# Attention over image quarters: second block's row maxima moved into the first block's steps, denominators taken apart from the weighting

### What does this kernel compute?

```python
def _L3_conv_ref(x, w1, b1, w2, b2, w3, b3):     # x here: _gn(x), (2, 32, 64, 64)
    N = Hh * Ww                                  # 4096
    xf = x.reshape(Bb, Cc, N)
    f1 = jnp.einsum('oc,bcn->bon', w1, xf) + b1[None, :, None]
    f2 = jnp.einsum('oc,bcn->bon', w2, xf) + b2[None, :, None]
    f3 = jnp.einsum('oc,bcn->bon', w3, xf) + b3[None, :, None]
    A = jax.nn.softmax(jnp.einsum('bcn,bcm->bnm', f1, f2), axis=-1)
    out = jnp.einsum('bcm,bnm->bcn', f3, A) + xf
    return out.reshape(Bb, Cc, Hh, Ww)
...
x = x + _L3_conv_ref(_gn(x), ...)
```

### What does the change do?

Only the first 8 rounds stay. The second block's maxima are taken in 16 half rounds of two row groups, each a 128x1024 maximum from one pair of banks (4 and 5), issued between the first block's score matmuls, which use the other two row groups. Score pairs of the first block have two pairs of PSUM banks in place of three. The values become 32 columns wide, in the four column groups. The denominators of the first block, and of the last step of the second, come from matmuls with a 32-column matrix of ones; in the other seven steps of the second block VectorE adds up the probabilities, and one set of ones matmuls sums them at the end. The reciprocal is taken of 64x256 instead of 32x512.

```diff
-ROUNDS = KEY_STEPS * 2
+ROUNDS = SUBQ * 2
-PROB_SLOTS, SCORE_PAIRS = 4, 3
+PROB_SLOTS, SCORE_PAIRS = 4, (2, 3)
+HALF_ROUNDS = [(0, 1), (0, 0), (0, 0)] + [(a, gp) for a in range(1, KEY_STEPS) for gp in (1, 0)][:-1]
+BY_VECTOR = ((), tuple(range(KEY_STEPS - 1)))
...
+            def largest_of_half(h):
+
+                t, half, gp = half_round(h)
+                v.wait_ge(half_scored, h + 1)
+                at = 2 * half + gp
+                v.reduce_max(maxes[:, t, at:at + 1], psum[:, ROUND_BANK:ROUND_BANK + 2, :], AXIS_XY).then_inc(half_maxed, 1)
...
+            def add_probs(a):
...
+                v.wait_ge(probs_ready, 2 * a + 2)
+                k = BY_VECTOR[j].index(u)
+                if k < 2:
+                    v.tensor_tensor(prob_sums[:, k, :], first, second, ALU.add).then_inc(probs_added, 1)
+                else:
+                    v.wait_ge(probs_added, added_through(a) - 1)
+                    v.tensor_tensor(prob_sums[:, 0, :], prob_sums[:, 0, :], first, ALU.add)
+                    v.tensor_tensor(prob_sums[:, 1, :], prob_sums[:, 1, :], second, ALU.add).then_inc(probs_added, 1)
...
             for i in range(ROUNDS):
                 largest(i)
-                if i == ROUNDS // 2 - 1:
-                    negated(0)
+            negated(0)
+            for h in range(2 * ROUNDS):
+                largest_of_half(h)
             negated(1)
-            for j in range(QBLOCKS):
-                divide_sums(j)
+            for a in range(QBLOCKS * KEY_STEPS):
+                add_probs(a)
+                if a == KEY_STEPS + 2:
+                    divide_sums(0)
+            divide_sums(1)
...
             for a in range(QBLOCKS * KEY_STEPS):
+                if a == KEY_STEPS:
+                    maxima_rows(1)
                 for i in range(2):
                     exponentials(2 * a + i)
-                if a == 1:
-                    maxima_rows(1)
...
+            def score_half_round(h):
+
+                t, half, gp = half_round(h)
+                wait(pe, half_maxed, h)
+                for k in range(2):
+                    g = 2 * gp + k
+                    last = pe.matmul(psum[:, ROUND_BANK + k, :], q_packed[QUARTER[g], P * t:P * t + P],
+                                     k_packed[QUARTER[g], BLK * half:BLK * half + BLK], start=True, stop=True)
+                last.then_inc(half_scored, 1)
...
+                if j == 0:
+                    wait(pe, probs_ready, pair - 1)
+                else:
+                    pe.wait_ge(probs_ready, 2 * KEY_STEPS if u == 0 else pair - 2)
...
             def weigh(a):
...
-                for g in (0, 2, 1, 3):
-                    half = slice(2 * C * (g // 2), 2 * C * (g // 2 + 1))
-                    last = pe.matmul(psum[half, WEIGHTED_BANK, :], f3[:, KEY_STEPS * g + u, :],
-                                     probs[:, (2 * a + g // 2) % PROB_SLOTS, BLK * (g % 2):BLK * (g % 2 + 1)],
-                                     start=u == 0 and g % 2 == 0, stop=u == KEY_STEPS - 1 and g % 2 == 1)
+                for g in range(QUARTERS):
+                    last = pe.matmul(psum[QUARTER[g], WEIGHTED_BANK, :], f3[:, KEY_STEPS * g + u, :], of_probs(a, g),
+                                     start=u == 0, stop=u == KEY_STEPS - 1)
+                if u in BY_VECTOR[j]:
+                    last.then_inc(summed, 1)
+
+            def sum_probs(a):
...
+                for g in range(QUARTERS):
+                    last = pe.matmul(psum[QUARTER[g], SUM_BANK_3, :], ones_32[:, :], of_probs(a, g),
+                                     start=len([w for w in range(u) if w not in BY_VECTOR[j]]) == 0, stop=j == 0 and u == KEY_STEPS - 1)
                 last.then_inc(summed, 1)
...
             for i in range(ROUNDS):
-                if i == ROUNDS // 2 + 1:
-                    turn_maxima(0)
                 score_round(i)
-            pe.wait_ge(ones_set, 2)
-            for a in range(QBLOCKS * KEY_STEPS):
-                score(a)
-                if a == 1:
-                    turn_maxima(1)
+            turn_maxima(0)
+            h = 0
+            for a in range(KEY_STEPS):
+                score(a, 0)
+                score_half_round(h)
                 if a:
                     weigh(a - 1)
+                score(a, 1)
+                if a < KEY_STEPS - 1:
+                    score_half_round(h + 1)
+                if a == 0:
+                    score_half_round(h + 2)
+                h = sum(s <= a for s, _ in HALF_ROUNDS)
+                if a:
+                    sum_probs(a - 1)
+            turn_maxima(1)
+            for a in range(KEY_STEPS, 2 * KEY_STEPS):
+                for i in range(2):
+                    score(a, i)
+                weigh(a - 1)
+                sum_probs(a - 1)
                 if a == KEY_STEPS + 2:
                     add_groups(0)
-            weigh(QBLOCKS * KEY_STEPS - 1)
+            weigh(2 * KEY_STEPS - 1)
+            sum_probs(2 * KEY_STEPS - 1)
+            spread_sums()
             add_groups(1)
```

More of the change, by code:

```diff
@@ L139, in build @@
         nm_rows = y_all[:, 3 * QLEN:3 * QLEN + QLEN // 2].bitcast(BF16)
+        at = 3 * QLEN + QLEN // 2
+        prob_sums = y_all[:, at:at + 2 * QLEN].rearrange("p (u n) -> p u n", u=2)
         nm_parts = hat_x_odd[:, 0:QLEN // 2].bitcast(BF16).rearrange("p (t n) -> p t n", t=KEY_STEPS)
         ones_h = hat_x_odd[:, QLEN // 2:QLEN // 2 + P // 2].bitcast(BF16)
-        stack_64 = hat_x_odd[:, QLEN // 2 + P // 2:QLEN // 2 + P // 2 + 2 * C]
+        ones_32 = hat_x_odd[:, QLEN // 2 + P // 2:QLEN // 2 + P // 2 + C]
         residual = xs[0:C, QLEN:2 * QLEN]
         flat_quads = quads[:, :, :].rearrange("p b n -> p (b n)")
-        values = QUARTERS * KEY_STEPS * 2 * C
-        f3 = flat_quads[:, 0:values].rearrange("p (t c) -> p t c", c=2 * C)
+        values = QUARTERS * KEY_STEPS * C
+        f3 = flat_quads[:, 0:values].rearrange("p (t c) -> p t c", c=C)
         probs = flat_quads[:, values:values + PROB_SLOTS * QLEN].rearrange("p (u n) -> p u n", u=PROB_SLOTS)
-        att_parts = scratch[:, 0:2 * BLK].rearrange("p (j n) -> p j n", j=QBLOCKS)
-        att_inverse, att_quotient = (scratch[0:C, 4 * BLK + BLK * k:4 * BLK + BLK * (k + 1)] for k in range(2))
+        att_parts = scratch[:, 0:4 * BLK].rearrange("p (j n) -> p j n", j=QBLOCKS)
+        att_inverse = scratch[2 * C:4 * C, 4 * BLK:4 * BLK + BLK // 2]
+        att_quotient = scratch[0:C, 5 * BLK:6 * BLK]
         conv_rep = sb("conv_rep", [P, TAPS, C])
@@ L196, in build @@
         value_bias = sb("value_bias", [C, 2])
-        maxes = sb("maxes", [P, KEY_STEPS, 2])
+        maxes = sb("maxes", [P, KEY_STEPS, 4])
         neg_max = sb("neg_max", [P, 3, SUBQ])
@@ L339, in build @@
         VALUE_BANKS, PICK_BANKS = (6, 7), (4, 5)
-        WEIGHTED_BANK, SPARE_BANK = 6, 7
+        ROUND_BANK, WEIGHTED_BANK, SUM_BANK_3 = 4, 6, 7
+        NM_BANKS = (SUM_BANK_3, ROUND_BANK)
         TOP = H // 2 + 2
@@ L375, in score_banks, with half_round, added_through @@
         def score_banks(pair):
-            return 2 * (pair % SCORE_PAIRS)
+            j, q = divmod(pair, 2 * KEY_STEPS)
+            return 2 * (q % SCORE_PAIRS[j])
+        def half_round(h):
+            a, gp = HALF_ROUNDS[h]
+            k = sum(other == gp for _, other in HALF_ROUNDS[:h])
+            return SUBQ + k // 2, k % 2, gp
+        def added_through(a):
+            return sum(KEY_STEPS * j + u <= a for j in range(QBLOCKS) for u in BY_VECTOR[j])
         QUADS_ON_SCALAR = ((0, 2), (1, 2), (2, 2), (3, 2), (0, 3), (1, 3))
@@ L605, in _ @@
             const(pool.memset(ones_h[:, :], 1.0))
-            for h in range(2):
-                const(pool.tensor_copy(stack_64[2 * C * h:2 * C * (h + 1), :], ident[2 * C * h:2 * C * (h + 1), 2 * C * h:2 * C * (h + 1)]))
-            pool.sem_inc(ones_set, 1)
+            const(pool.memset(ones_32[:, :], 1.0), ones_set)
             for r in range(QUARTERS):
@@ L654, in _ @@
                 pool.wait_ge(outs_read, TILES)
-            const(pool.memset(f3[:, :, C:2 * C], 1.0), ones_set)
         @block.vector
@@ L1165, in largest @@
                 v.reduce_max(maxes[:, t, half:half + 1], psum[:, 4 * half:4 * half + 4, :], AXIS_XY).then_inc(maxed, 1)
+            def largest_of_half(h):
[3 more added lines that the diff above has]
+                v.reduce_max(maxes[:, t, at:at + 1], psum[:, ROUND_BANK:ROUND_BANK + 2, :], AXIS_XY).then_inc(half_maxed, 1)
             def negated(j):
-                v.wait_ge(maxed, ROUNDS // 2 * (j + 1))
+                if j == 0:
+                    v.wait_ge(maxed, ROUNDS)
+                else:
+                    v.wait_ge(half_maxed, 2 * ROUNDS)
                 here = slice(SUBQ * j, SUBQ * (j + 1))
@@ L1187, in negated @@
                 v.tensor_tensor(to_groups(2), of_groups(2), to_groups(1), ALU.subtract).then_inc(nm_ready, 1)
+            def add_probs(a):
+                j, u = divmod(a, KEY_STEPS)
+                if u not in BY_VECTOR[j]:
```

(75 more changed lines are left out.)

14 lines of the change are left out of this document (7 added, 7 removed).

### What did one profiled run look like?

How to read it: one execution, slowest core, us unless ns; L and a number is a source line. 1 busy time by engine, 2 the same in 40 slices (tenths; PEclk the granted TensorE clock), 3 DMA queues, 4 the chain that set the end, 5 groups by cost and what they waited for, 6 DMA issues and landing times.

```text
span 558.6 us, 7213 instructions; the slowest of 8 cores (546.6 to 558.6 us)
## 1 busy us (share of the span) xinstructions
PE 447.5 (80%) x2632; PEld 253.5 (45%) x2632; DVE 388.5 (70%) x718; ACT 322.9 (58%) x396; POOL 58.3 (10%) x80
## 2 busy tenths in 40 slices
PE   0893879999999999363658888898989586589994
PEld 0253668888888888220514333333333231122221
DVE  5936569999999999788637566657665559960033
ACT  2757367666766676257475868787777030035661
POOL 7999000000000000000500000000000000000000
PEclk9998789999999999756785999999999988859998
DMA  4215753453656640000001000000000000000000
GB/s 85 59 42 94 126 138 86 123 133 97 137 107 112 142 98 2 2 0 1 14 13 26 2 1 1 0 0 2 1 1 0 2 4 0 1 0 1 2 5 5
DMA packets 25790, 23.22 MB, mean 42 GB/s; under 512 B 4616, under 2 KB 24912, under 8 KB 25616
## 3 DMA queue, kind: packets, MB, share of 16 engines
q1 hardware_dynamic: 25744, 22.65, 18.9%
HBM read 20.74 MB, written 1.18 MB: 39 GB/s over the span
## 4 chain that ended last, share of the span: by engine, by line
PE 62%; DVE 20%; ACT 7%; issue 6%; DMA 4%; SPq 2%; DVEq 0%; ACTq 0%
PE psum L1568 22%; PE psum L1673 8%; DVE maxes L1165 6%; PE psum L1683 5%; PE psum L1838 5%; PE psum L1579 3%; DMA products_or_attention<-positions 3%; PE psum L1826 3%; PE psum L1663 3%; PE psum L1526 2%; DVE tile_data L991 2%; PE psum L1591 2%; ACT and_products_or_weighted L1392 2%; SPq L416 1%; DVE quads L364 1%
## 5 line engine op out<-in xcount | busy, mean ns | idle before, releaser
L1673 PE MATMUL psum<-e_rows_or_l_or_quad_rows,products_or_attention 126*128 126x320 f32 (+1 forms) x256 | 85.0, 454 | 9.4 <-DVE tile_data L991 4.5
L1568 PE MATMUL psum<-e_rows_or_l_or_quad_rows 128*128 128x256 f32 x288 | 69.4, 399 | 13.4 <-ACT e_rows_or_l_or_quad_rows L1279 9.5
L1673 PEld LDWEIGHTS psum<-e_rows_or_l_or_quad_rows,products_or_attention 126*128 126x128 f32 x256 | 45.1, 198 | 52.5 <-issue 23.7
L1568 PE MATMUL psum<-e_rows_or_l_or_quad_rows,hat_x_odd_or_band_images 128*128 128x256 f32 x288 | 68.8, 385 | 0.0
L1568 PEld LDWEIGHTS psum<-e_rows_or_l_or_quad_rows 128*128 128x128 f32 x288 | 56.7, 201 | 21.6 <-issue 9.7
L774 DVE TENSOR_TENSOR and_products_or_weighted<-psum,tile_data 128x384 f32<-128x384 f32 x96 | 52.2, 543 | 14.4 <-PE psum L1568 14.1
L1568 PEld LDWEIGHTS psum<-e_rows_or_l_or_quad_rows,hat_x_odd_or_band_images 128*128 128x128 f32 x288 | 52.4, 190 | 8.8 <-issue 3.0
L1392 ACT ACTIVATE e_rows_or_l_or_quad_rows<-psum 128x1024 f32<-128x1024 f32 (+1 forms) x40 | 37.2, 931 | 32.5 <-PE psum L1664 25.0
L991 DVE SCALAR_TENSOR_TENSOR tile_data<-and_products_or_weighted,psum 128x320 f32<-128x320 f32 x64 | 30.3, 485 | 32.8 <-PE psum L1673 32.2
L1456 ACT ACTIVATE quads<-psum 128x1024 f32<-128x1024 f32 x32 | 31.1, 1021 | 36.7 <-PE psum L1826 36.7
L774 DVE TENSOR_TENSOR products_or_attention<-psum,tile_data 128x384 f32<-128x384 f32 x96 | 52.0, 541 | 0.0
(11 more groups left out here) (225 smaller groups left out, 753.3 us busy)
## 6 DMA issues: line engine op xcount, KB each, us to landing
products_or_attention<-positions SPq DMA_DIRECT2D x30, 576.0 KB, 8.4
products_or_attention<-positions SPq DMA_DIRECT2D x4, 288.0 KB, 12.4
oth_or_stacked_positions<-in_x SPq DMA_DIRECT2D x4, 256.0 KB, 4.7
positions<-scratch SPq DMA_DIRECT2D x4, 256.0 KB, 2.1
oth_or_stacked_positions<-quads SPq DMA_DIRECT2D x16, 40.0 KB
x_own_packed<-in_x_packed SPq DMA_DIRECT2D x1, 512.0 KB, 4.3
off_w<-in_off_w SPq DMA_DIRECT2D x9, 3.4 KB, 3.7
conv_rep<-in_conv_w SPq DMA_DIRECT2D x4, 36.0 KB, 6.7
```

What stands on the lines that cost most here:

```text
L1568: last = pe.matmul(MIX[ky][:, PAIR_TAP * kx:PAIR_TAP * (kx + 1)], hat_x[n % 2][:, 3 * ky + kx, :], img_t[:, 2 * n + ky:2 * n + ky + ROWS4, ...
L1673: pe.matmul(psum[:, MIX_BANKS[at % MIX_DEPTH], 0:PATCH * k], patches[0:SOURCES, s, b, :], hats_u[half][0:SOURCES, b, :, :].rearrange("p k ...
```

### How long did it take before?

| | us |
|---|---|
| median of 3 runs | 563.28 (562.48 to 563.64) |
| the profiled execution's own time | 560.3 |
| its span, core 4 (the slowest) | 558.6 |
| spans of the other cores | 546.6 to 558.4 |

### What happened to the run time?

New time over old: 1.009, so slower.

The changed kernel takes 566.31 us (median, 564.29 to 568.21) against 561.25 us of the kernel before on the same chips: a ratio of 1.009, interval 1.0067 to 1.0114. It is slower, by 5 us; 556.2 us with 7 us gained had been forecast. One execution of each kernel was some per cent slower (577.13 us before; 594.03 us after, with the cores of one die at a mean granted clock of 0.85); it counts in the two medians, but not in the range and the ratio.

The account below looks back on a forecast made before the run. VectorE was taken to limit the rounds, TensorE the steps. Terms 15.5 - 13.8 + 4.5 - 2 + 1 = 5.2 us, plus 2 us for the clock, made about 7 us less: 556.2 us, range 550.5 to 560.5.

Parts of the forecast that it names:

- Eight rounds taken out: Front of the attention stage: first scores can follow at 479.0 us rather than 494.94 us, 15.5 us gained.
- a chain of 2.3 us twice a step: First block's steps: matmul, maximum and handover through one bank pair make 4.5 us against 3.07; 11.5 us lost over eight steps.
- Half clock, which cost the kernel before 3 us in its first two steps, avoided by denser work: Start of the steps: first scores ran at half clock, losing 3 us; denser work may avoid this, counted as 2 us.
- The second block 4.5 us shorter: Second block's eight steps: VectorE's additions set about 2.5 us a step, TensorE needing 2.2 us; 4.5 us gained.
- copying the maxima between the blocks: Between the two blocks: copying the second maxima costs 1 us.
- the division: Second block: the first block's division falls inside VectorE's adding and costs another 1 us.
- At the end 1 us saved: End: reciprocal over half the columns saves 1.7 us of 3.35; extra sums on TensorE give back 0.7 us.
- a way to a slower kernel: First block: matmuls do not overlap across row groups, steps about 6 us, 12 us more, 568 us; slower overall given 0.06.

### Why was the prediction wrong?

The forecast was 556.2 us, 7 us faster; the kernel came out 0.9% slower (566.31 us against 561.25). The main cause is that moving the second block's maxima into the first block's steps lengthened those steps by more than the eight rounds had cost: with the maxima put back ahead of the steps, and everything else of the change kept, the kernel took 559.18 us, 0.33% under the kernel before (interval down to 0.67% under, up to equal), and the attention stage (first maximum to last addition, mean of the eight cores) 94.2 us in place of 101.1. The first block went from 26.2 us to 47.9 us on the mean of the cores, while taking eight rounds out of the front gave back 15.3 us. About 6 us of the loss is half clock in the first two of the longer steps, as worked out below.

**Where the time in the first block went.** On the slowest cores of the two profiled executions the first block went from 27.8 us to 47.9 us, 20.1 us more. Eight steps at full clock, 4.91 us each in place of 3.07: 14.7 us. A third half round in the first step: 2.45 us. A longer handover between the blocks: 0.8 us. Those make 42.5 us (8 x 4.91 + 2.45 + 0.8), and the remaining 5.4 of the 47.9 us are half clock; the kernel before lost 3.2 us at the start of its steps on its slowest core (27.8 - 8 x 3.07).

**What makes a step 4.91 us.** The half rounds use the two row groups that a score pair leaves idle. But before the change none was idle: both score pairs stood together and all four groups streamed at once, in 0.97 us. Groups become idle only when the pairs are pulled apart, and then each pair costs nearly as much as both did. With the half rounds' maxima cut to an eighth of the columns, the step was 4.36 us. So of the 1.85 us added, 1.14 us come from two score stages of 1.17 us in place of one of 1.20, and 0.16 us from slightly longer weighting and ones products; the half rounds' matmuls beside the scores add next to nothing. The other 0.55 us is the chain through the one pair of banks: matmuls 1.17 us, maximum 1.23, handover 0.05, twice a step. In the first two steps, at half clock, the same cut of the maxima saved 3.0 us.

**Step by step.**
- Eight rounds taken out, 15.5 us gained: right, 15.3 us on the mean of the cores.
- In the first block two score stages of about 1.25 us, weighting 0.9, ones products 0.9, and a chain of 2.3 us twice a step, so 4.5 us a step: the mechanism was right, the chain was 2.45 us. It had been put together from half of a 2.21 us maximum, and the 128x1024 maximum takes 1.23 us; the matmuls beside another pair take 1.17 us to their end. Over eight steps this is 3.3 us short (8 x 0.41).
- Half clock, which cost the kernel before 3 us in its first two steps, avoided by denser work, 2 us gained: this is the step that failed in direction, and the largest miss. The changed kernel had half clock on all eight cores, for 20 to 24 us without a break, from the last rounds to near the end of the second step; the kernel before had 3 to 9 us of it in its first steps on six cores and none on two, and its first block was 26.2 us on the mean against 24.2 us on those two, 2.0 us lost. The first two steps took 17.6 us; on the two cores that kept full clock, in a kernel with added matmuls in the rounds and two half rounds a step, they took 9.6 us, 12.05 us with a third half round's 2.45 us added. By this estimate the half clock costs 5.5 us, 3.5 us more than the 2.0 us before, where a gain of 2 was counted. With the matmuls of the rounds doubled, and 12 more behind them, which cost nothing under the 2.2 us maxima, the kernel took 563.84 us instead of 566.31.
- The second block 4.5 us shorter, of which copying the maxima between the blocks and the division each give back 1 us: the copying came to 0.8 us, counted above. Without it 3.5 us were forecast, and the block went from 25.6 us to 24.2 us on the mean, 1.3 us (24.5 us on the slowest core). Steps without the division take 2.20 us, but after it ScalarE waits 2.89 us for VectorE's additions, as the row below shows (slowest core), and the next exponentials wait for VectorE again. On six cores half clock came back for 3.4 to 4.4 us at the end of this block and the block took 24.35 to 24.56 us; on the two where it came only behind the last exponentials it took 23.64 us.

```profile
547.80 1.94 ACT L1503 ACTIVATE quads<-psum 128x1024 f32<-128x1024 f32 x2 [2.89 <-DVE products_or_attention L1226]
```

- At the end 1 us saved: 0.2 us on the mean. Six of the eight cores saved 0.5 us; the other two had half clock there and lost 0.7 us.

Together the misses are 0.2 us in the rounds, 9.0 us in the first block and the copying behind it (3.3 of it the step and 5.5 the half clock), 2.2 us in the second block and 0.8 us at the end: the 12.2 us between 7.2 us gained, as the terms add up, and 5.0 us lost. The forecast had also priced a way to a slower kernel: interleaved matmuls that don't overlap, steps of 6 us and a time of 568 us. The measured 566.31 us is near that figure by chance, as the matmuls did overlap and the step was 4.91 us.

**What the half clock says about the sum.** Two cores of the kernel with added matmuls and two half rounds a step had full clock from the rounds to the end of the first block. From the first maximum to the start of the second block they took 62.1 us. The changed kernel took 68.4 to 68.5 us for it, and the kernel with the maxima put back 61.1 to 61.6 us on its five cores with full clock in the steps. So by this estimate moving the maxima costs about 1 us at full clock, and about 6 of the 7 us that it does cost are half clock. The whole stage of those two cores, 3.5 us of half clock in the second block included, was 95.0 and 95.1 us, against 94.1 and 94.3 us on the two cores of the kernel before that had full clock in all their steps: without half clock the whole change would about break even. The longer steps eat the 15 us, and the half clock makes the loss. That the changed kernel as it is would take this time with the clock held at full was not run.

The Trainium skill, in "TensorE: Matmul & The Clock Gate", section "What's actually happening", says that the clock gate is set by how busy TensorE has been recently. For the rounds the runs agree: TensorE busy 13.64 of 15 us kept full clock, where 6.69 of 12 us was followed by half. For the steps they do not agree, if busy means matmuls under way: with the score pairs apart and no half rounds, TensorE was busy for 40.0 of 40 us and granted half clock all the time, and the measurement decides.

### What carries over to other kernels?

A row group of TensorE is free only if nothing else in the present order uses it: look whether the matmuls that leave it idle would run together if left together, and price the order, not only the added work. Work that is handed through a single pair of banks can't turn faster than matmul plus consumer plus handover, here 1.17 + 1.23 + 0.05 us, however busy TensorE is beside it. And before shortening a stretch in which TensorE waits, look at the granted clock of the stretch behind it: the dense steps may begin, and stay for a while, at half speed.

### What did the runs show of the hardware?

TensorE can be busy all the time and still be granted 1.2 GHz, for 40.0 of 40 us on one core. The order score pair (two of four row groups, 1.84 us at half clock), weighting, score pair, ones products ran at half clock on all eight cores in two kernels: in the one with the half rounds left out for the whole of the first block, 62 us on core 0, and in the one with 16 rounds ahead of the steps from the second step on at the latest, where six cores came in at 2.4 GHz and fell to 1.2 GHz within two steps. The same order with half rounds streaming on the other two row groups ran at 2.4 GHz from the third step to the end of the block, and its step was 4.91 us instead of 8.22. So adding matmuls on idle row groups, with the maxima taken from them, made the stage 16 us shorter (117.1 to 101.1 us). No run varied the share of the array in use by itself, so what exactly holds the clock down stays open.

Two score matmuls alone and two with two more on the other row groups both make a stage of 1.17 to 1.18 us at full clock, with the negated maxima ahead of them counted in. All four together make one of 1.20 us.
